# Shared down projection by quarters over eight resident result tiles, spilled quarters two chunks sooner, and loads re-timed around the routing

### What is the reference?

```python
x = layernorm(x + attention(x))            # 32 heads, 8 KV heads, head size 64
logits = x @ gate_w.T                      # 8 experts
topk_w, topk_ids = top_k(softmax(logits), 2)
gates = scatter(topk_w / sum(topk_w))      # (T, 8)
h = silu(x @ w_gate[e]) * (x @ w_up[e])    # 2048 -> 1408, per expert
routed = sum_e gates[:, e] * (h @ w_down[e])
shared = (silu(x @ sw_gate) * (x @ sw_up)) @ sw_down
x = layernorm(x + routed + shared)
```

### Which lines change?

- At the end all eight `fin` tiles stay in SBUF, and the shared down projection runs quarter by quarter over the eight tiles; the 16 gated additions stand between the additions of units 2 to 17, the statistics with the third and fourth quarters. The stores follow one another after the loads on SyncE's queue.
- The spilled down quarters are done after chunks 1, 2, 3 and 6 of the next main expert, before 3, 4, 5 and 7; the load of the last one is issued at chunk 2, before at 4.
- Around the routing GpSimd issues the token gathers before the gate/up tiles that are used once, of which there are four; these go out among the last shared chunks, the last two casts after them, and the first two spilled chunks (`go`) at the end of the first expert.
- Two loads of residual tiles for the first norm move from SyncE's queue to ScalarE's. A wait of VectorE on the normed rows' stores moves to a later place. Some tiles get other addresses.

```diff
-GU_ONCE = (18, 19)
+GU_ONCE = (18, 19, 20, 21)
+XO_AT = (90, 144)
-SWD_AT = (4, 6, 8, 10)
-SPILL_DOWN_AT = {3: 0, 4: 1, 5: 2, 7: 3}
+SWD_AT = (4, 7, 9, 10)
+SPILL_DOWN_AT = {1: 0, 2: 1, 3: 2, 6: 3}
...
     def load_go(e, o):
-        if o >= RGO:
+        if o < RGO:
+            e.wait_ge(s_eu, v_done(*chunk_at(GU_ONCE[2 + o])))
+        else:
...
         for k in range(RGU):
             load_gu(e, k)
-        pool_casts(e, NPRE1, NPRE)
...
         for k in range(RGU, NF):
             load_gu(e, k)
-        for k in GU_ONCE:
-            load_gu(e, k)
         e.wait_ge(s_tkl, 16)
         for g in range(RYG):
             gather(e, g // 4 + 1, g % 4)
-        e.wait_ge(s_rd, R_SPI)
-        for o in range(RGO):
-            load_go(e, o)
         for c in range(NF - RGU, NF):
             if 5 <= c < 9:
                 g = c - 5 + RYG
                 gather(e, g // 4 + 1, g % 4)
             load_gu(e, c + RGU)
+            if 6 <= c < 10:
+                load_gu(e, GU_ONCE[c - 6])
+        pool_casts(e, NPRE1, NPRE)
...
-                if late and c == 4:
+                if late and c == 2:
                     load_down(e, late, 3)
...
+                if i == 0 and c == NF - 1:
+                    e.wait_ge(s_rd, R_SPI)
+                    for o in range(RGO):
+                        load_go(e, o)
...
         e.wait_ge(s_eu, last)
-        for t in range(2, 4):
+        for t in range(2, NT):
+            if t == 5:
+                e.wait_ge(s_ed, 16 * NI)
             e.dma_start(fin[t][:], Y1F[128 * t:128 * (t + 1), :]
                         ).then_inc(s_yl[t], 16)
...
         for u in range(4 * NT):
-            t, q = u // 4, u % 4
+            q, t = u // NT, u % NT
...
-        e.wait_ge(s_y1d, 16 * NT)
+        e.wait_ge(s_y1f[1], 16)
         shared_hidden(0)
...
+        for n in range(4 * NT):
+            q, t = n // NT, n % NT
+            final_added(n)
+            if 2 <= n < 2 + 2 * NT:
+                final_gated(n)
+            if q >= 2:
+                e.wait_ge(s_sa, n + 1)
+            if q == 2:
+                e.wait_ge(s_fs, 2 * t + 2)
+                final_stats(t, range(3))
+            if q == 3:
+                final_stats(t, (3,))
+                e.wait_ge(s_fb, 3 * NT + t + 1)
+                e.bn_aggr(fst[:, 4 * t:4 * t + 2],
+                          bnf[:, 24 * t:24 * (t + 1)]).then_inc(s_fd, 1)
+                if t >= 1:
+                    final_scale(t - 1)
         final_scale(NT - 1)
```

More of the change, by code:

```diff
@@ L201, in build_nc @@
     hTo = [sb(f"hTo{i}", 37888 + 1024 * i if i < 5 else
-              141312 + 1024 * (i - 5) if i < 9 else
+              137216 + 1024 * (i - 5) if i < 9 else
               210944 if i == 9 else 6272, [128, CAP], BF16)
@@ L206, in build_nc @@
           for i in range(RGU)]
-    gux = [sb(f"gux{i}", 190464 + 8192 * i, [128, 32 * 128], BF16)
-           for i in range(2)]
+    gux = [sb(f"gux{i}", 190464 + 8192 * i if i < 2 else
+              RD + 8192 * (i - 2), [128, 32 * 128], BF16) for i in range(4)]
     wd = [sb(f"wd{i}", (67584, 78848, RE)[i], [128, NF * 512], BF16)
           for i in range(RWD)]
-    Ygt = [sb(f"Ygt{i}", (90112, 94208, 206848, 133120, 137216)[i],
+    Ygt = [sb(f"Ygt{i}", (90112, 94208, 206848, 133120, 141312)[i],
               [128, D], BF16) for i in range(RYG)]
     gs = [sb(f"gs{i}", 98304 + 1024 * i, [128, 512], BF16) for i in range(2)]
-    hst = [sb(f"hst{i}", 141312 + 2048 * i, [128, TC], BF16)
+    hst = [sb(f"hst{i}", 137216 + 2048 * i, [128, TC], BF16)
            for i in range(2)]
@@ L219, in build_nc @@
            for i in range(4)]
-    hTs = sb("hTs", 43008, [128, NF * TC], BF16)
-    swd = [sb(f"swd{i}", (RD, 116736, 133120, 100352)[i],
+    hTs = sb("hTs", 100352, [128, NF * TC], BF16)
+    swd = [sb(f"swd{i}", (RD, 122880, 43008, 54272)[i],
               [128, NF * 512], BF16) for i in range(4)]
-    fin = [sb(f"fin{i}", (RA, RA + 8192, 162816, 171008)[i], [128, D], F32)
-           for i in range(4)]
+    fin = [sb(f"fin{i}", (RA, RA + 8192, 162816, 171008, 134144, 179200,
+                          26624, 34816)[i], [128, D], F32)
+           for i in range(NT)]
+    bnf = sb("bnf", 7424, [128, 24 * NT], F32)
     rload = [sb(f"rload{i}", 67584 + 8192 * i, [128, 2 * D], BF16)
@@ L343, in build_nc @@
     s_y1f = [sem(f"y1_f32_stored{i}") for i in range(NT)]
-    s_gu = s_wo[1:]
+    s_gu = s_wo[1:] + [sem("gate_up_once_ld")]
     s_go = s_wv[:RGO]
@@ L352, in build_nc @@
     s_sd = sem("shared_down")
-    s_yl = s_qxl
+    s_yl = s_y1f
     s_gtp = sem("g_transposed")
@@ L371, in build_nc @@
     s_out = s_xl
-    GU0, SWD0, GO0, WDO0, YL0, OUT0 = 16, 16, 16, 32, 128, 32
+    GU0, SWD0, GO0, WDO0, YL0, OUT0 = 16, 16, 16, 32, 16, 32
     KTv = KTA[:].rearrange("p (k s) -> p k s", s=TEXT)
@@ L448, in build_nc @@
         extra = k in GU_ONCE
-        GU_SLOT.append(RGU if extra else k % RGU if k < GU_ONCE[0]
-                       else (k - 2) % RGU)
+        GU_SLOT.append(RGU + GU_ONCE.index(k) // 2 if extra else
+                       k % RGU if k < GU_ONCE[0] else
+                       (k - len(GU_ONCE)) % RGU)
         same = [i for i in range(k) if GU_SLOT[i] == GU_SLOT[k]]
@@ L725, in sync_program @@
                             ).then_inc(s_qxl[s % 4], 16)
[L726 to L729, removed]
         e.wait_ge(s_qsc, 4 * NT)
@@ L765, in sync_program @@
                         ).then_inc(s_yl[t], 16)
-        e.wait_ge(s_eu, v_done(NP - 1, 8))
+        e.wait_ge(s_eu, v_done(NP - 1, 6))
         e.wait_ge(s_hst[0], 16 * 6)
@@ L776, in sync_program @@
             e.wait_ge(s_sc[a], 16 * NI)
[L777 to L784, removed]
-            if t >= 3:
[L786 to L794, removed]
+        for t in range(NT):
+            if t >= 3:
+                e.wait_ge(s_fs, 2 * (t - 2))
+            e.dma_start(rload[t % 3][:],
+                        PK[256 * t:256 * (t + 1), :]
+                        .rearrange("(p j) d -> p (j d)", j=2)
+                        ).then_inc(s_rl[t % 3], 16)
+        for t in range(NT):
+            e.wait_ge(s_fy, t + 1)
+            e.dma_start(Y[128 * t:128 * (t + 1), :], fin[t][:]
+                        ).then_inc(s_out[t % 4], 16)
         for i in range(4):
@@ L1088, in pe_program @@
                 k = chunk(main, fc)
-                e.wait_ge(s_gu[GU_SLOT[k]], GU0 + GU_TURN[k])
+                e.wait_ge(s_gu[GU_SLOT[k]], GU_TURN[k] +
+                          (GU0 if GU_SLOT[k] <= RGU else 0))
                 gate_up(main, fc, chunk_tile(k), shapes[0])
@@ L1175, in act_program @@
                          ).then_inc(s_ae, 1)
+            if G in XO_AT:
+                t = XO_AT.index(G)
+                e.dma_start(ACC[t][:], XO[128 * t:128 * (t + 1), :]
+                            ).then_inc(s_xl[0], 16)
         for t in range(NT + 2):
@@ L1229, in act_program @@
             e.wait_ge(s_fn, 2 * (t + 1))
-            e.activation(fin[t % 4][:], fin[t % 4][:], AF.Identity,
+            e.activation(fin[t][:], fin[t][:], AF.Identity,
                          bias=fst[:, 4 * t + 3:4 * t + 4],
@@ L1422, in route @@
         done(e.memset(Ygt[3][:], 0.0))
+        e.wait_ge(s_y1d, 16 * NT)
         done(e.memset(Ygt[4][:], 0.0), R_YGT)
@@ L1658, in dve_program, with final_added, halves_by, final_gated @@
                         gathered_copied(*turned_at_down(n, q, a))
[L1660 to L1680, removed]
+        def final_added(n):
+            q, t = n // NT, n % NT
+            e.wait_ge(s_sd, n + 1)
+            if q == 0:
+                e.wait_ge(s_yl[t], YL0 + 16)
+            elif halves_by(n - 1, t):
+                e.wait_ge(s_fs, halves_by(n - 1, t))
+            fq = fin[t][:, 512 * q:512 * (q + 1)]
+            e.tensor_tensor(fq, fq, psd[n % 7][:], ALU.add).then_inc(s_sa, 1)
+        def halves_by(n, t):
+            last = min(2 * t + 2, max(0, n - 1))
+            return last if last > 2 * t else 0
+        def final_gated(n):
+            h = n - 2
+            t, j = h // 2, h % 2
+            if j == 0:
+                e.wait_ge(s_rl[t % 3], 16 * (t // 3 + 1))
+            else:
+                e.wait_ge(s_fs, h)
+            e.wait_ge(s_sa, NT * ((n - t) // NT) + t + 1)
+            e.scalar_tensor_tensor(
+                fin[t][:], rload[t % 3][:, D * j:D * (j + 1)],
+                gg12[:, 2 * t + j:2 * t + j + 1], fin[t][:],
+                ALU.mult, ALU.add).then_inc(s_fs, 1)
+        def final_stats(t, chunks):
+            for c in chunks:
+                e.bn_stats(bnf[:, 24 * t + 6 * c:24 * t + 6 * (c + 1)],
+                           fin[t][:, 512 * c:512 * (c + 1)]
+                           ).then_inc(s_fb, 1)
         def final_scale(t):
```

### What did one profiled run look like?

The page is one execution under the profiler, slowest core; times in us unless marked ns, Lnnn a source line. Parts: engine busy times, 40 slices in busy tenths (PEclk is TensorE's granted clock), DMA queues, the critical chain, the costliest instruction groups (busy, mean ns, idle before and its releaser), DMA issues.

```text
span 1805.2 us, 26870 instructions; the slowest of 8 cores (1777.6 to 1805.2 us)
## 1 busy us (share of the span) xinstructions
PE 1521.1 (84%) x11613; PEld 920.0 (51%) x11668; DVE 681.2 (38%) x946; ACT 576.3 (32%) x776; POOL 289.9 (16%) x382
## 2 busy tenths in 40 slices
PE   4997997959999999957998885896889777896595
PEld 1443444636666454423475754674565756565242
DVE  1553664748787655501121211221121212110098
ACT  1221337959999311100012121231212212122112
POOL 3020001000000000312111222332343123221000
PEclk9998998979999999878999997998999888998798
DMA  9989997999999956998469999969996999949955
GB/s 159 173 140 125 113 110 114 129 141 115 116 120 118 207 149 175 218 130 181 105 122 221 195 224 204 182 137 214 262 168 141 182 222 216 180 99 217 296 207 220
DMA packets 66533, 304.55 MB, mean 169 GB/s; under 512 B 26976, under 2 KB 27360, under 8 KB 40800
## 3 DMA queue, kind: packets, MB, share of 16 engines
q0 software_dynamic: 49584, 202.65, 72.4%
q1 hardware_dynamic: 15680, 96.00, 15.7%
q10 hardware_dynamic: 1152, 4.19, 0.6%
HBM read 557.36 MB, written 93.45 MB: 361 GB/s over the span
## 4 chain that ended last, share of the span: by engine, by line
PE 54%; DMA 34%; DVE 6%; POOL 2%; issue 2%; ACT 1%; SPq 0%; ACTq 0%; DVEq 0%; POOLq 0%
DMA go<-wgu,spidx 8%; PE pd L1068 7%; PE Sps L898 6%; PE AOps L927 6%; PE pc L937 6%; PE pQ L854 5%; DMA wd<-wdn_b,spidx 4%; DMA Ygt<-y1d,idxall 4%; DMA pk<-Dsb,idxall 4%; PE pG L1042 4%; PE pU L1050 3%; PE pG L987 3%; PE pV L833 3%; PE pK L813 3%; DMA QTA<-r_all 3%; PE pU L995 2%
## 5 line engine op out<-in xcount | busy, mean ns | idle before, releaser
L1174 ACT ACTIVATE F<-Sps 128x1024 bf16<-128x1024 f32 x288 | 280.4, 1025 | 34.6 <-PE Sps L905 34.6
L1199 ACT ACTIVATE gs<-pG 128x512 bf16<-128x512 f32 x143 | 85.5, 598 | 525.6 <-PE pG L1042 353.4
L1068 PE MATMUL pd<-wd,hT 128*128 128x0 bf16 x1408 | 207.9, 295 | 39.6 <-ACT Dsb L1211 21.1
L1042 PE MATMUL pG<-ygT,gu 128*128 128x0 bf16 x1376 | 186.6, 295 | 16.0 <-issue 8.3
L898 PE MATMUL Sps<-QTA,KTA 70*128 70x512 bf16 (+3 forms) x768 | 175.0, 329 | 20.5 <-DMA QTA<-r_all 18.7
L1642 DVE TENSOR_TENSOR hT<-gs,pU 128x512 bf16<-128x512 bf16 x88 | 60.6, 688 | 326.9 <-PE pU L1050 326.9
L1211 ACT ACTIVATE Dsb<-pd 128x512 bf16<-128x512 f32 x176 | 96.5, 600 | 253.9 <-PE pd L1068 212.2
L927 PE MATMUL AOps<-F,VA 128*128 128x512 bf16 (+3 forms) x768 | 172.9, 327 | 0.2 <-ACT F L1174 0.2
L1050 PE MATMUL pU<-ygT,gu 128*128 128x0 bf16 x1376 | 170.7, 279 | 0.0
L1068 PEld LDWEIGHTS pd<-wd,hT 128*128 128x128 bf16 x1408 | 98.4, 100 | 134.1 <-ACT Dsb L1211 20.6
L1042 PEld LDWEIGHTS pG<-ygT,gu 128*128 128x128 bf16 x1376 | 140.0, 105 | 33.8 <-DMA gu<-wgu 8.3
(11 more groups left out here) (208 smaller groups left out, 1651.2 us busy)
## 6 DMA issues: line engine op xcount, KB each, us to landing
gu<-wgu POOLq DMA_DIRECT2D x97, 1024.0 KB, 17.8
wdn_b<-wdn POOLq DMA_DIRECT2D x32, 1408.0 KB, 45.4
wd<-wdn_b SPq DMA_DIRECT2D x32, 1408.0 KB, 15.8
wqT<-wqt POOLq DMA_DIRECT2D x8, 1024.0 KB, 62.8
woT<-wot POOLq DMA_DIRECT2D x16, 512.0 KB, 20.2
ACC<-xo SPq DMA_DIRECT2D x8, 1024.0 KB, 20.6
y1f<-ACC SPq DMA_DIRECT2D x8, 1024.0 KB, 5.8
fin<-y1f SPq DMA_DIRECT2D x8, 1024.0 KB
```

The source lines that it names most:

```text
L1042: i = e.matmul(pG[v % 2][:].shape_from_register(shape), w[:, 128 * a:128 * (a + 1)], yT[:, CAP * a:CAP * (a + 1)].shape_from_register(shap ...
L1068: i = e.matmul(pd[m % 3][:].shape_from_register(shapes[1 + a]), h[fc][:, 128 * a:128 * (a + 1)], wd[d % RWD][:, 512 * fc:512 * (fc + 1)] . ...
L1174: e.activation(F[G % 4][:], Sps[G % 2][:], AF.Exp).then_inc(s_ae, 1)
```

### How fast was the old version?

| what | value |
|---|---|
| time, median of 3 | 1822.99 us |
| profiled execution: its time, span of the slowest core | 1807.08 us, 1805.2 us |
| spans of the 8 cores | 1777.6 to 1805.2 us |
| TensorE busy | 1521.1 us (84%) |
| VectorE busy | 681.2 us (38%) |
| ScalarE busy | 576.3 us (32%) |
| chain that ended last | PE 54%, DMA 34%, DVE 6% |
| one cast of down weights, from issue to landing | 45.4 us (median) |
| one gate/up chunk, from issue to landing | 17.8 us (median) |

### What happened to the run time?

Faster: a run takes 0.59% less time than it did.

The changed kernel takes 1811.09 us (median of 4 runs, 1810.15 to 1814.47), the kernel before 1822.38 us (median of 4, 1821.54 to 1823.39). The ratio is 0.9941, with a 95% interval of 0.9924 to 0.9958: 11 us faster, where 24 us were forecast, though inside the forecast range. Some runs of the experiments were disturbed and are left out; of two kernels only two runs are left, and they are given singly.

What follows compares the result with a forecast made beforehand. The prediction took the kernel as bound in turn by DMA and by the engine a late transfer holds up. Its terms, 13 + 13 - 2 = 24 us saved, gave 1799 us, between 1774 and 1821.

Steps and rivals of the forecast that it cites:

- The order around the routing: Shared gate and up part: about 25 of 35 us of TensorE pauses saved, 12 given back behind it, 13 us remain.
- the full stretch up to 800 us: From 740 to 800 us: DMA engines full, TensorE busy 39.96 of 60 us, pauses of 20.0 and 15.3 us.
- The spilled down quarters two chunks sooner: Three expert groups: last quarter's load starts about 7 us sooner in each; three times 7 is 21, counted as 13.
- the wait that ends: Last of the three groups: TensorE's wait of 10.25 us, ended by the load of the last spilled down quarter.
- The new end: Last 97 us: VectorE's sum stays, starting a few us earlier; six residual tiles precede routed rows, stores bunch; 2 us lost.
- slower case: Casts and spilled chunks cost all saved before; late routed rows and bunched stores cost 15 us: about 1830 us, slower 0.12.

### Why was the prediction right in its direction and twice too large?

The main cause of the measured 11 us is two gains, of 11 to 13 us and of about 15 us, cut by a loss of 13 to 18 us at the new end; the spilled quarters, of which 13 us were expected, gave nothing. With GpSimd's old order around the routing the changed kernel is 11 to 13 us slower (ratio to the kernel before 1.0015 instead of 0.9941); with two loads of residual tiles back in SyncE's queue it took 1828.35 and 1822.94 us instead of 1811.09; with the old end it is 13 to 18 us faster (ratio 0.9868). The sum is 8 us with the sizes by medians and 15 us with those by ratios, the residual loads counted as 15 us in both, and the measured 11 lies between. The forecast of 24 us was made of 13, 13 and 2 lost.

- **The order around the routing, forecast as 13 us: right in its sum, and luckily so.** It was counted as 25 us saved in the shared gate and up part and 12 given back behind it, and the whole measures 11 to 13 us. But with the old order put back the shared part ends 33 us later (914 against 880 us, medians of the eight cores), so about 33 us were saved and some 20 given back: both were counted too small, and the errors cancelled. The two casts of down weights left the shared part to end a pause of 20 us there. With these two alone put back the shared part ends 18 us later, and yet the kernel is 8 to 14 us faster, so their move lost more than it saved. The gain comes from the rest of the new order (the gathers first, two more gate/up chunks in tiles of their own, the first spilled chunks later), which no run takes apart. The forecast also placed the wait for gathered rows in the full stretch up to 800 us; the longer of its two waits, 10.7 us, stood at 828 to 839 us.
- **The spilled down quarters two chunks sooner, forecast as 13 us: wrong, it is nothing.** With the old places the ratio to the kernel before is 0.9942 (0.9922 to 0.9961), with the new ones 0.9941 (0.9924 to 0.9958), which leaves no room for 13 us. The step that failed was to take the wait that ends for the wait that binds. The 26.5 us for the spilled weights did go, but the spilled rows' scatter is still issued at chunk 7, at 1210.0 us in one group where it was 1211.3 with the old places, and the tile that it frees came 7 us later. The waits for the evacuation and for gate/up chunks grew until the three together were 66.5 us, against 67.4 us with the old places.
- **The new end, forecast as 2 us lost: 13 to 18 us, with one cause named but not sized and one missed.** VectorE's work kept its sum, and the forecast named one cause, six residual tiles ahead of the routed rows in one queue. But it gave that no duration in its sum; only its slower case put the end at 15 us, about what was measured. The wait was 9.5 us on the slowest core (6.7 to 12.4 on the eight), and putting the first two loads of routed rows ahead of the last three tiles won 5 to 8 us back. The forecast had VectorE start a few us earlier; its first gated addition starts 8 us later in the stretch. Another 6.7 us of waits were not foreseen: the forecast saw eight stores in the last quarter, not the eight normalizations of 2.09 us on ScalarE that go with them, each with the next tile's square root behind it. They set a pace of 2.76 us a tile. These two waits are nearly all of the 16.2 us by which the stretch grew, from 97.5 to 113.7 us. That the ScalarE part is worth its 6.7 us is read from the trace; no run took it away.
- **The two residual tiles on ScalarE's queue, not counted at all: worth about 15 us.** Before, these two transfers of 1 MB were issued at 333 and 342 us between the small loads of query rows, which go out 9 us apart, and TensorE then paused 18.7 us for the query rows; after, there is no such pause. The pause stood in the waits before the change with its full length, and the forecast has no term for it.

The smaller parts of the change (a later wait of VectorE, an earlier load of the shared hidden rows, other addresses) were not put back alone; the sum above leaves them little.

The Trainium skill says in DMA: Bandwidth & Descriptors, section Queues, rings and completion order, that each DMA engine takes the descriptors of one issuing queue in their order and goes round the queues that have work. By that rule a load behind two large ones in one queue is taken up after both, and one in another queue takes turns with them; the 18.7 us that went, and the 9.5 us that came with six tiles ahead of the routed rows, agree with it. The residual loads were also moved in time, to 380 and 434 us; no run here tells the queue from the moment.

### What carries over to other kernels?

Look through the waits for every tensor whose transfer shares a queue with one that the change moves, in both directions: two large effects here that the forecast missed or undersized (about 15 us won, a wait of 9.5 us) were urgent loads behind patient ones. Where transfers are full, ending a wait is worth what the chain behind it can use, here nothing of 26.5 us; follow it to the next transfer and to the place in program order where that is issued before counting. And when work is regrouped so that the last stage of all tiles comes at once, price that stage on its own engine, here eight times 2.76 us, and not only the sum of the busiest one.

### What was not expected of the hardware?

With two transfers of 1 MB put back among loads of 2 and 10 KB in the same queue, TensorE waited 15.6 to 23.6 us for the small ones on the eight cores; in the kernel before, at a DMA share of 0.98 from 280 to 560 us, these two took 40.1 us from issue to landing by the median. And moving two casts of down weights from one full stretch to another changed the time by 8 to 14 us, though the bytes are the same: on core 3 they are issued at 722 us with the casts put back and at 882 us in the kernel after.
